# One mask for four diagonal blocks, and the row maxima subtracted in the lower half of the array

## Chip, core and metric

The kernel runs on one core of a Trainium2 chip. The metric is the device time of one execution in microseconds; a lower number is better. The names of the engines are those of the profile: PE multiplies matrices (PEld are its weight loads), DVE, ACT and POOL are the vector, scalar and GpSimd engines, SP only issues DMAs.

## What is computed

The reference is one layer over `x` [4, 512, 256] and a context [4, 512, 128]: a gated attention and then a gated mixture of experts.

```python
def _L0_xattn_ref(x, cross_input, Wk, bk, ..., Wp, bp):
    scale = 1.0 / np.sqrt(16)
    q, k, v = _heads(x @ Wq + bq), _heads(x @ Wk + bk), _heads(x @ Wv + bv)
    att = einsum('bhqd,bhkd->bhqk', q, k) * scale
    att = where(causal, att, -inf)
    y = einsum('bhqk,bhkd->bhqd', softmax(att), v)
    qc, kc, vc = _heads(x @ Wcq + bcq), _heads(ctx @ Wck + bck), _heads(ctx @ Wcv + bcv)
    y = y + einsum('bhqk,bhkd->bhqd', softmax(einsum('bhqd,bhkd->bhqk', qc, kc) * scale), vc)
    return y.transpose(0, 2, 1, 3).reshape(B, T, C) @ Wp + bp

x = x + tanh(g_xattn) * _L0_xattn_ref(layernorm(x), ctx_512, ...)
x = x + tanh(g_ffn) * _L0_ffn_ref(layernorm(x), router_w, w1, w2)   # 8 experts, top 2
```

There are 4 batches, 16 heads of 16 channels, and 512 queries and keys, so every head has one causal score matrix of 512 x 512 (here called self) and one unmasked one (cross).

## The kernel before

**Stages.** First come the projections of all four batches. For each batch PE makes 8 banks of q and k (NPT) and 4 banks of v (one for each 128 rows). ACT writes the high half of a q or k bank, DVE the low half (`s_pjlo`), and DVE alone takes the v banks out with their bias (`v_all`, L632). The attention follows, and after it the routing and the experts, which the change does not touch.

**Attention.** A batch is walked in four steps (`g`), each with four heads (`j` = 0 to 3). An odd head's q and k lie in partitions 64 to 127, an even head's in 0 to 63 (`rows_of`), so that its matmuls contract over 64 rows and use the upper or the lower half of the array. A step has eight units, `u`: four blocks of 128 keys of self and four of cross. In each unit PE makes the transposed scores of two pairs of heads (L980, one matmul a head), subtracts each query's maximum by a second matmul that picks one row of `maxrow` (L983), and multiplies the exponentials of the unit before by `v_all` (`values`, L937, fp32, four 32-column tiles side by side). ACT takes the exponential of a pair (L572), and POOL clears what lies above the diagonal (L491).

**Maximum tiles.** The maxima of a group of heads are made ahead of its step. A group has 26 tiles (NM), and each one is a bank of 512 scores that DVE reduces to row maxima in `negmax`: 16 cross tiles (L864, reduced by L681), four `self3` (queries 384 to 511, L683), four `self02` (L685 and L686) and two `self1` (L688). A self tile consists of matmuls of 64 rows (L859), and behind each one a matmul of the full array that adds the mask `future` to its last 128 columns (L861). Then `turn_max` transposes `negmax` (L885), and DVE copies the eight rows of the result twice, to partitions 0 and 64 of `maxrow` (L692, L693). The tiles of all kinds pass through a ring of three banks: PE may fill a bank only when DVE has freed the tile three places earlier (`s_free`). The order is written out by hand: the tables FIRST, SHARED and FINAL say how many tiles stand in each unit, and `cuts` how they are spread behind the first pair, the second pair and `values`. The 26 tiles of the very first group stand ahead of the attention with nothing beside them (the prologue).

**Other tiles of the ring.** `turn_self` and `turn_cross` transpose the summed output; DVE divides by the sum (L698, L704, L706) and adds the two halves into `y` (L709). `turn_y` and `project` make the output projection.

Of the kernel before, what the change touches and what calls it, by code (L numbers as in the profile page):

```python
# [14 lines left out]
P = 128  # L15
# [4 lines left out]
def flamingo_layer(nc, x, ctx_512, g_xattn, g_ffn, Wk, bk, Wq, bq, Wv, bv, Wck, bck, Wcq, bcq,  # L20
# [39 lines left out]
    def rows_of(j):  # L60
        return slice(64 * (j % 2), 64 * (j % 2) + 64)

# [13 lines left out]
    with ExitStack() as whole:  # L76
# [157 lines left out]
        s_link = sem("s_link")  # L234
        s_xa = sem("s_xa")
# [20 lines left out]
        with ExitStack() as phase:  # L256
# [25 lines left out]
            bias_row = sb("bias_row", [P, 2, C], F32)  # L282
# [12 lines left out]
            pick = sb("pick", [P, 8, P], F16)  # L295
# [3 lines left out]
            negmax = sb("negmax", [P, 2, TT, 8], F32)  # L299
# [16 lines left out]
            def store(sp, b):  # L316

                for n in range(NPT):
                    sp.wait_ge(s_pjlo, b * NPJ + n + 1)
# [10 lines left out]
            def _(sp):  # L330
# [23 lines left out]
                for n, v in enumerate((bv, bcv)):  # L354
                    sp.dma_start(bias_row[:, n, :], v.partition_broadcast(P)).then_inc(s_load, 16)
# [17 lines left out]
                sp.dma_start(tbp[:], bp.partition_broadcast(P)).then_inc(s_tbp, 16)  # L373
                load_x(1)
# [63 lines left out]
            def _(pool):  # L438
# [8 lines left out]
                pool.memset(maxrow[:], 0.0).then_inc(s_consts, 1)  # L447
# [10 lines left out]
                for h in range(2):  # L458
                    pool.affine_select(out=pick[:], in_=pick[:], compare_op=ALU.not_equal, fill=1.0,
                                       pattern=[[-1, 8], [0, P]], base=-64 * h, channel_multiplier=1).then_inc(s_consts, 1)  # L460
# [15 lines left out]
                pool.wait_ge(s_tbp, 17)  # L476
# [4 lines left out]
                pool.wait_ge(s_rowout, 1)  # L481

                def batch(b, first, last):
                    for g in range(G):
                        for u in range(4):
# [7 lines left out]
                                               channel_multiplier=-1).then_inc(s_causal, 1)  # L493
                        if g == 0 and not first:
                            pool.wait_ge(s_var2, b)
                            pool.tensor_tensor(rstd[:], var_eps[:], half_neg[:], ALU.pow).then_inc(s_rstd2, 1)
# [17 lines left out]
                batch(B - 1, False, True)  # L514

            @block.scalar
            def _(act):
# [24 lines left out]
                act.wait_ge(s_load, 16 * 15)  # L542
# [10 lines left out]
                act.wait_ge(s_pjlo, B * NPJ)  # L553
# [40 lines left out]
            def _(dve):  # L594
# [28 lines left out]
                def projected(b, n):  # L623
                    if n < NPT:
                        dve.wait_ge(s_pjhi, b * NPT + n + 1)
# [948 lines left out]
```

## Time and profile before

| | |
|---|---|
| median of 3 runs | 737.88 us (736.14 to 738.58) |
| the profiled execution | 736.16 us |
| its span in the trace | 734.4 us |
| PE busy | 611.1 us, 83% of the span |
| DVE busy | 534.8 us, 73% |
| ACT busy | 363.0 us, 49% |
| POOL busy | 232.0 us, 32% |

In the trace the projections end at about 77 us, the attention at about 528 us, and the rest belongs to the experts. The end of a matmul is modelled in these records and overlaps the next one's start, so the distance from start to start tells more than the busy time.

### The profile page before, as it was taken

What the parts mean: (1) busy time and instruction counts of PE and PEld (TensorE: products, weight loads), DVE (VectorE), ACT (ScalarE), POOL (GpSimd) and SP (SyncE); (2) the same over time, 40 slices, a digit from 0 to 9 for tenths busy, and PEclk for the clock granted to TensorE, in tenths of its full rate; (3) what the DMA queues carried; (4) which work ended last, traced back from release to release, by engine and by line L of the source; (5) the groups of instructions that cost most, each with busy time, mean ns of one, the idle gap of its engine ahead of it and who ended that gap; (6) DMA issues with size and microseconds to landing.
All of it is one profiled execution on the core that took longest, in us unless ns stands there. A gap on an engine that the chain in (4) does not pass through costs nothing. (4 is left out here: it accounts for less than half of the span.)

```text
span 734.4 us, 13551 instructions
## 1 busy us (share of the span) xinstructions
PE 611.1 (83%) x5251; PEld 304.8 (42%) x5251; DVE 534.8 (73%) x1060; ACT 363.0 (49%) x519; POOL 232.0 (32%) x266
## 2 busy tenths in 40 slices
PE   4999889999999999999999999999411678989850
PEld 2555223333333333333333333332211677878740
DVE  4787868888888878987887887931489555656527
ACT  4444025656554655545656555668141455656530
POOL 5000002122121211110220112333175588888830
PEclk9999759999999999999999999999855799999995
DMA  7899301120111310111210212100150122222229
GB/s 161 268 311 380 134 0 31 58 87 29 58 58 42 103 58 1 59 58 58 87 58 11 77 59 86 59 1 29 37 193 28 45 73 79 79 79 79 79 90 302
DMA packets 50243, 65.85 MB, mean 90 GB/s; under 512 B 6993, under 2 KB 41169, under 8 KB 50193
## 3 DMA queue, kind: packets, MB, share of 16 engines
q1 hardware_dynamic: 46448, 54.94, 22.7%
q0 software_dynamic: 3744, 10.23, 4.5%
q8 instruction: 33, 0.54, 0.3%
q14 instruction: 18, 0.14, 0.1%
HBM read 41.69 MB, written 21.89 MB: 87 GB/s over the span
## 5 line engine op out<-in xcount | busy, mean ns | idle before, releaser
L572 ACT ACTIVATE arena<-bank 128x1024 f32<-128x1024 f32 (+3 forms) x256 | 213.3, 865 | 192.4 <-PE bank L983 190.1
L681 DVE TENSOR_REDUCE negmax<-bank 128x1 f32<-128x512 f32 x256 | 160.4, 679 | 9.3 <-PE bank L864 8.6
L937 PE MATMUL bank<-arena,v_all 128*32 128x512 f32 (+3 forms) x1024 | 116.6, 527 | 1.1 <-POOL arena L491 0.7
L980 PE MATMUL bank<-q_st,k_st 64*128 64x512 f16 (+3 forms) x512 | 108.9, 346 | 2.3 <-ACT arena L572 1.7
L983 PE MATMUL bank<-maxrow,pick 64*128 64x512 f16 (+3 forms) x512 | 106.9, 340 | 0.0
L490 POOL TENSOR_TENSOR pool_tick<-half_neg 128x1 f32<-128x1 f32 x64 | 12.6, 197 | 280.4 <-ACT arena L572 280.4
L864 PE MATMUL bank<-k_st,q_st 64*128 64x512 f16 x256 | 90.1, 399 | 11.8 <-DVE negmax L681 3.3
L859 PE MATMUL bank<-k_st,q_st 64*128 64x512 f16 (+3 forms) x256 | 80.0, 312 | 3.1 <-DVE negmax L681 2.8
L1405 DVE TENSOR_TENSOR h_lo<-h,h_hi 128x512 f16<-128x512 f32 x39 | 27.0, 693 | 49.6 <-ACT h_hi L1228 49.6
L1183 POOL DMA_INDIRECT xs<-x_dram,source x39 | 57.2, 1467 | 14.8 <-issue 9.5
L1509 PE MATMUL bank<-xt,w_slot 128*128 128x128 f16 x936 | 60.1, 222 | 0.0
L861 PE MATMUL bank<-future,ident_bf 128*128 128x128 bf16 x256 | 59.8, 233 | 0.0
L864 PEld LDWEIGHTS bank<-k_st,q_st 64*128 64x128 f16 x256 | 22.0, 94 | 83.8 <-DVE negmax L681 48.9
L1194 POOL DMA_INDIRECT ys_dram<-y_sb,target x39 | 49.0, 1257 | 22.5 <-ACT y_sb L1235 13.3
L1509 PEld LDWEIGHTS bank<-xt,w_slot 128*128 128x128 f16 x936 | 55.3, 99 | 0.0
L1522 PE MATMUL bank<-w_slot,h_hi 128*128 128x256 f16 x312 | 53.2, 273 | 0.6 <-DVE h_lo L1405 0.6
L1400 DVE COPY w_slot<-arena 128x4096 f16 x39 | 48.0, 1233 | 2.1 <-issue 0.9
L861 PEld LDWEIGHTS bank<-future,ident_bf 128*128 128x128 bf16 x256 | 24.6, 96 | 52.8 <-issue 44.3
L859 PEld LDWEIGHTS bank<-k_st,q_st 64*128 64x128 f16 x256 | 24.0, 94 | 50.8 <-DVE negmax L686 11.7
L683 DVE TENSOR_REDUCE negmax<-bank 128x1 f32<-128x512 f32 x64 | 41.7, 684 | 3.9 <-PE bank L861 3.1
L1522 PE MATMUL bank<-w_slot,h_lo 128*128 128x256 f16 x156 | 42.5, 273 | 0.0
L1220 ACT ACTIVATE xt<-bank 128x512 f16<-128x512 f16 x39 | 23.2, 596 | 37.4 <-PE bank L1495 37.1
(201 smaller groups left out, 940.3 us busy)
## 6 DMA issues: line engine op xcount, KB each, us to landing
k_dram<-arena SPq DMA_DIRECT2D x32, 256.0 KB, 3.2
q_st<-q_dram SPq DMA_DIRECT2D x16, 512.0 KB, 3.9
k_st<-k_dram SPq DMA_DIRECT2D x16, 512.0 KB, 4.6
q_dram<-arena SPq DMA_DIRECT2D x16, 256.0 KB, 3.4
w_early<-in_L_ffn_w_dram SPq DMA_DIRECT2D x8, 512.0 KB, 3.7
w_in<-in_L_ffn_w_dram SPq DMA_DIRECT2D x8, 512.0 KB, 4.5
arena<-ys_dram SPq DMA_DIRECT2D x8, 512.0 KB, 7.4
arena<-in_x_dram SPq DMA_DIRECT2D x4, 512.0 KB, 5.4
```

Of the source, the lines that this page charges most:

```text
L572: act.activation(probs[:, u % 4, 2 * pair:2 * pair + 2, 0:n], bank[:, 2 * pair:2 * pair + 2, 0:n], ACT.Exp).then_inc(s_exp, 1)
L681: ins = dve.tensor_reduce(negmax[:, par, q, 4 + a:5 + a], bk_, X, ALU.max, negate=True)
L859: pe.matmul(bk_[:, to:to + width], q_st[rows_of(j), slot, 0, j // 2, q * P:(q + 1) * P], k_st[rows_of(j), slot, 0, j // 2, 0:width], start ...
L861: return pe.matmul(bk_[:, to + width - P:to + width], ident_bf[:], future[:], start=False, stop=True)
L864: return pe.matmul(bk_, q_st[rows_of(a), slot, 1, a // 2, q * P:(q + 1) * P], k_st[rows_of(a), slot, 1, a // 2, :], start=True, stop=True)
L937: last = pe.matmul(bank[32 * j:32 * j + 32, SUM_BANK, q0:T], v_all[:, b if g >= 0 else b - 1, half, kt, h:h + 32], probs[:, kt, j, 0:T - q ...
L980: pe.matmul(bank[:, j, 0:T - q0], k_st[rows_of(j), g, half, piece, kt * P:(kt + 1) * P], q_st[rows_of(j), g, half, piece, q0:T], start=Tru ...
L983: last = pe.matmul(bank[:, j, 0:T - q0], pick[rows_of(j), 4 * half + j, :], maxrow[rows_of(j), g % 2, q0:T], start=False, stop=True)
L1183: pool.indirect_dma_start(xs[:, s % RB, :], None, x2_dram[:, :], bass.IndirectOffsetOnAxis(ap=source[:, s:s + 1], axis=0)).then_inc(s_xs[s ...
L1194: pool.indirect_dma_start(ys_dram[:, :], bass.IndirectOffsetOnAxis(ap=target[:, s:s + 1], axis=0), y_sb[:, s % YB, :], None).then_inc(s_yo ...
L1509: last = pe.matmul(bank[:, 2 + par, m * P:(m + 1) * P], w_slot[:, n, 0, w, at:at + P], xt[:, par, 2 * a + k, :], start=(k == 0 and w == 0 ...
L1522: last = pe.matmul(bank[:, 4 + par, 0:C], h[:, par, m, :], w_slot[:, n, 1, w, m * C:(m + 1) * C], start=(m == 0 and h is h_hi and w == 0), ...
```

## The change

1. The self tiles are cut anew. `below31` holds the unmasked keys of query blocks 3 and 1 of a head, `below2` those of query block 2 of two heads, and `diagonal` the four diagonal blocks of two heads and two query blocks. In `diagonal` one matmul of the full array writes the mask to all 512 columns, and four matmuls of 64 rows add the scores. There are still 26 tiles. DVE reduces the parts below the diagonal into `negbelow`, and one small minimum (L723 after) joins them to the diagonal's.
2. The self tiles come first in a group, and heads are taken in the order 1, 3, 0, 2. In a pair the odd head's scores come first.
3. `negmax` has 128 columns, so that its transpose fills 128 rows, and one copy takes all of them to `maxrow`. An even head's maxima lie in rows 0 to 31 and an odd head's in rows 32 to 63, and the picking matmul contracts over those 32 rows.
4. ACT takes the v banks out, without bias. The bias of v and of cross v goes through Wp once and is added to `tbp`: eight small DMAs fetch it, DVE makes its two halves, and PE multiplies six matmuls behind the projections.
5. POOL adds the two halves of the output into `y`; DVE writes only `part`.

```diff
-            return [("cross", j, q, g) for q in range(TT) for j in range(4)] + \
-                   [("self3", j, 0, g) for j in range(4)] + [("self02", j, 0, g) for j in range(4)] + \
-                   [("self1", 0, 0, g), ("self1", 1, 0, g)]
+            return [("below31", j, 0, g) for j in (1, 3, 0, 2)] + [("below2", h, 0, g) for h in range(2)] + \
+                   [("diagonal", h, q, g) for q in (0, 2) for h in range(2)] + \
+                   [("cross", j, q, g) for q in range(TT) for j in (1, 3, 0, 2)]
...
+                    pe.matmul(bk_.rearrange("p (i n) -> p i n", i=4), ident_bf[:],
+                              future[:].unsqueeze(1).broadcast_to([P, 4, P]), start=True, stop=False)
+                    for i in range(4):
+                        row = q + i // 2
+                        last = own(a + 2 * (i % 2), row, slice(row * P, (row + 1) * P), i * P, False, i == 3)
...
-                                    for j in pair:
+                                    for j in pair[::-1]:
                                         pe.matmul(bank[:, j, 0:T - q0], k_st[rows_of(j), g, half, piece, kt * P:(kt + 1) * P],
                                                   q_st[rows_of(j), g, half, piece, q0:T], start=True, stop=False)
                                     for j in pair:
-                                        last = pe.matmul(bank[:, j, 0:T - q0], pick[rows_of(j), 4 * half + j, :],
-                                                         maxrow[rows_of(j), g % 2, q0:T], start=False, stop=True)
+                                        rows = slice(32 * (j % 2), 32 * (j % 2) + 32)
+                                        last = pe.matmul(bank[:, j, 0:T - q0], pick[rows, 2 * half + j // 2, :],
+                                                         maxrow[rows, g % 2, q0:T], start=False, stop=True)
...
-                        dve.tensor_copy(maxrow[64:72, a % 2, :], bank[0:8, at, :])
-                        ins = dve.tensor_copy(maxrow[0:8, a % 2, :], bank[0:8, at, :])
+                        ins = dve.tensor_copy(maxrow[:, a % 2, :], bk_)
...
-                            dve.tensor_tensor(part[:], o[:, :, :, 0:D], r, ALU.mult).then_inc(s_link, 1)
-                            link = link + 1
-                            dve.wait_ge(s_link, link)
-                            ins = dve.tensor_tensor(yg, yg, part[:], ALU.add)
+                            wait(dve, s_yadd, 4 * b + a)
+                            ins = dve.tensor_tensor(part[:], o[:, :, :, 0:D], r, ALU.mult)
...
+                    for t in range(TT):
+                        n = NPT + t
+                        act.wait_ge(s_pj, b * NPJ + n + 1)
+                        act.activation(v_all[:, b, :, t, 0:H * VW].rearrange("p a (h d) -> p a h d", h=H)[:, :, :, 0:D],
+                                       bank[:, 3 + n % 4, :].rearrange("p (a h d) -> p a h d", a=2, h=H),
+                                       ACT.Copy).then_inc(s_vout, 1)
...
+                pe.wait_ge(s_vout, B * TT)
+                pe.wait_ge(s_bsum, 3)
+                for k in range(KT):
+                    for w, l in ((w_hi, 0), (w_lo, 0), (w_hi, 1)):
+                        last = pe.matmul(bank[:, 0, 0:C], bias_hl[:, l, k, :], w[:, CP + k, :],
+                                         start=(k == 0 and w is w_hi and l == 0), stop=(k == KT - 1 and l == 1))
+                last.then_inc(s_brow, 1)
```

What PE has in a row. L980 and L983 are the scores and the picks of a pair of heads, L859 and L861 a self tile and its mask, L937 `values`. Before, in the last units of the first batch's first step, ahead of the turn to cross tiles:

```order
L980 MATMUL bank<-q_st,k_st 128x512 x2
L983 MATMUL bank<-maxrow,pick 128x512 x2
L859 MATMUL bank<-k_st,q_st 128x128
L861 MATMUL bank<-future,ident_bf 128x128
L859 MATMUL bank<-k_st,q_st 128x384
L861 MATMUL bank<-future,ident_bf 128x128
L859 MATMUL bank<-k_st,q_st 128x256
L861 MATMUL bank<-future,ident_bf 128x128
L859 MATMUL bank<-k_st,q_st 128x256
L861 MATMUL bank<-future,ident_bf 128x128
L937 MATMUL bank<-arena,v_all 32x512 x4
```

After the change, in the first units of the same step, with L928 for the mask and L915 for the blocks of 64 rows (L1042, L1046 and L998 are scores, picks and `values`):

```order
L1042 MATMUL bank<-q_st,k_st 128x384 x2
L1046 MATMUL bank<-maxrow,pick 128x384 x2
L928 MATMUL bank<-future,ident_bf 128x512
L915 MATMUL bank<-k_st,q_st 128x128 x4
L1042 MATMUL bank<-q_st,k_st 128x384 x2
L1046 MATMUL bank<-maxrow,pick 128x384 x2
L928 MATMUL bank<-future,ident_bf 128x512
L915 MATMUL bank<-k_st,q_st 128x128 x4
L920 MATMUL bank<-k_st,q_st 128x512
L998 MATMUL bank<-arena,v_all 32x512 x4
```

Four turns to the full array and back for two tiles have become one turn for each tile. A unit with four cross tiles on PE, before:

```order
L980 MATMUL bank<-q_st,k_st 128x512 x2
L983 MATMUL bank<-maxrow,pick 128x512 x2
L864 MATMUL bank<-k_st,q_st 128x512
L980 MATMUL bank<-q_st,k_st 128x512 x2
L983 MATMUL bank<-maxrow,pick 128x512 x2
L864 MATMUL bank<-k_st,q_st 128x512 x2
L937 MATMUL bank<-arena,v_all 32x512 x4
L864 MATMUL bank<-k_st,q_st 128x512
```

The rows of such a unit after the change are the same eight, under other line numbers; what differs is that L1046 contracts over 32 rows and that the first tile behind each pair is an odd head's. DVE's queue for one whole group, from the first batch (the group that is made in its first step), before:

```order
L681 TENSOR_REDUCE negmax<-bank 128x1 x16
L683 TENSOR_REDUCE negmax<-bank 128x1 x4
L685 TENSOR_REDUCE negmax<-bank 128x1
L686 TENSOR_REDUCE negmax<-bank 128x1
...
L688 TENSOR_REDUCE negmax<-bank 128x2 x2
L681 TENSOR_REDUCE negmax<-bank 128x1 x2
L692 CAST maxrow<-bank 8x512
L693 CAST maxrow<-bank 8x512
```

And after:

```order
L728 TENSOR_REDUCE negbelow<-bank 128x1
L729 TENSOR_REDUCE negbelow<-bank 128x1
...
L731 TENSOR_REDUCE negbelow<-bank 128x2 x2
L735 TENSOR_REDUCE negmax<-bank 128x2x2 x4
L723 TENSOR_TENSOR negmax<-negmax,negbelow 128x3x2x2
L725 TENSOR_REDUCE negmax<-bank 128x1 x16
...
L739 CAST maxrow<-bank 128x512
```

The reductions have the same columns in other cuts, one copy of `maxrow` is gone and one small minimum is new.

## Rows read from the trace of the kernel before

**Rows 1.** The page: busy time and share of the span of each engine.

```profile
PE 611.1 (83%) x5251; PEld 304.8 (42%) x5251; DVE 534.8 (73%) x1060; ACT 363.0 (49%) x519; POOL 232.0 (32%) x266
```

**Rows 2.** Windows: stretch, length, busy PE, PEld, DVE, ACT, POOL, clock, DMA, GB/s.

```profile
120.00:480.00 360.00, 345.73 (x2732) 130.51 (x2728) 303.23 (x591) 199.96 (x249) 70.28 (x119) 1.00 0.17 58
180.50:189.50 9.00, 9.00 (x67) 3.31 (x59) 5.72 (x13) 4.26 (x5) 1.36 (x4) 1.00 0.24 86
190.00:199.50 9.50, 8.42 (x76) 3.08 (x73) 8.98 (x16) 5.08 (x8) 1.57 (x4) 1.00 0.03 11
```

**Rows 3.** Waits of 120 to 480 us: total, times, longest.

```profile
DVE negmax L685 <- PE bank L861: 23.1, 42, 1.1
DVE negmax L688 <- PE bank L861: 14.0, 21, 1.1
```

**Rows 4.** Timeline from 183 us, self tiles on PE: start, length, instruction.

```profile
182.73 0.39 PE L980 MATMUL bank<-q_st,k_st 64*128 64x512 f16 x2
...
182.95 0.38 PE L983 MATMUL bank<-maxrow,pick 64*128 64x512 f16 x2
...
183.17 0.22 PE L859 MATMUL bank<-k_st,q_st 64*128 64x128 f16 x1
...
183.32 0.23 PE L861 MATMUL bank<-future,ident_bf 128*128 128x128 bf16 x1
...
183.48 0.33 PE L859 MATMUL bank<-k_st,q_st 64*128 64x384 f16 x1
...
184.50 0.23 PE L861 MATMUL bank<-future,ident_bf 128*128 128x128 bf16 x1
...
184.66 1.07 PE L937 MATMUL bank<-arena,v_all 128*32 128x512 f32 x8
```

**Rows 5.** Timeline of PE from 190 us: an odd head's tile ahead of scores.

```profile
189.87 0.39 PE L864 MATMUL bank<-k_st,q_st 64*128 64x512 f16 x1
189.87 0.28 PE L980 MATMUL bank<-q_st,k_st 64*128 64x256 f16 x1
...
190.09 0.27 PE L980 MATMUL bank<-q_st,k_st 64*128 64x256 f16 x1
```

**Rows 6.** Timeline of DVE from 187.5 us.

```profile
191.39 0.42 DVE L706 TENSOR_TENSOR part<-bank,rec 128x256 f32<-128x256 f32 x1
191.85 0.42 DVE L709 TENSOR_TENSOR y<-y,part 128x256 f32<-128x256 f32 x1
192.19 3.07 DVE L681 TENSOR_REDUCE negmax<-bank 128x1 f32<-128x512 f32 x5
195.29 0.68 DVE L692 CAST maxrow<-bank 8x512 f16<-8x512 f32 x1
195.99 0.68 DVE L693 CAST maxrow<-bank 8x512 f16<-8x512 f32 x1
```

**Rows 7.** DVE groups of 120 to 480 us: busy, mean ns, idle before.

```profile
L753 DVE TENSOR_SCALAR var_eps<-mean_var 128x4 f32<-128x4 f32 x3 | 0.5, 170 | 0.1
```

**Rows 8.** Timeline of the start: SP issues bias loads, DVE waits.

```profile
9.32 0.43 SPq L355 DMA_DIRECT2D bias_row<-in_L_xattn_bcv_dram  x1
...
14.38 0.17 DVE L646 TENSOR_SCALAR bias_col<-bias_col 128x4 f32<-128x4 f32 x1 [2.21 <-DMA g_in<-in_g_ffn_dram]
```

**Rows 9.** Waits of 10 to 120 us.

```profile
PE bank L831 <- DVE v_all L632: 2.4, 3, 0.8
...
PE bank L838 <- DVE arena L626: 0.8, 3, 0.3
```

**Rows 10.** Timeline where projections end and the prologue begins.

```profile
77.42 0.59 PE L864 MATMUL bank<-k_st,q_st 64*128 64x512 f16 x3 [1.51 <-DVE v_all L632]
```

**Rows 11.** Timeline of PE in the prologue: its self tiles, and its end.

```profile
86.35 0.61 PE L859 MATMUL bank<-k_st,q_st 64*128 64x512 f16 x1
86.89 0.29 PE L861 MATMUL bank<-future,ident_bf 128*128 128x128 bf16 x1
...
96.89 1.01 PE L885 MATMUL bank<-ident,negmax 128*8 128x128 f32 x4 [0.88 <-DVE negmax L688]
```

More of the change, by code:

```diff
@@ L61, in rows_of, with max_of @@
         return slice(64 * (j % 2), 64 * (j % 2) + 64)
+    def max_of(j, half):
+        return 32 * (j % 2) + 2 * half + j // 2
     VW = D + 1
@@ L481, in _, with add_cross @@
                 pool.wait_ge(s_rowout, 1)
+                def add_cross(g, free):
+                    pool.wait_ge(s_free, free)
+                    yg = y[:, :, g % G * 64:(g % G + 1) * 64]
+                    pool.tensor_tensor(yg, yg, part[:].rearrange("p t j d -> p t (j d)"), ALU.add).then_inc(s_yadd, 1)
                 def batch(b, first, last):
@@ L493, in batch @@
                                                channel_multiplier=-1).then_inc(s_causal, 1)
+                            if u == 2 and not (first and g == 0):
+                                add_cross(g - 1, turned(b, g - 1, 1, last))
                         if g == 0 and not first:
@@ L514, in _ @@
                 batch(B - 1, False, True)
+                n = sum(len(tiles) for g in range(G) for tiles in step_tiles(g, False, True))
+                add_cross(G - 1, ring_index(B - 1, n)[0] + 1)
             @block.scalar
@@ L649, in projections @@
                     transposed_low(b)
-                    for n in range(NPJ):
+                    for n in range(NPT):
                         projected(b, n)
@@ L660, in _ @@
                 transposed_low(B - 1)
-                for n in range(NPJ):
+                for n in range(NPT):
                     projected(B - 1, n)
-                dve.wait_ge(s_tbp, 16)
+                dve.wait_ge(s_tbp, 16 * 9)
+                dve.tensor_tensor(bias_y[:], bias_v[:, 0], bias_v[:, 1], ALU.add).then_inc(s_bsum, 1)
+                dve.wait_ge(s_bsum, 1)
+                by = bias_y[:].unsqueeze(2).broadcast_to([P, KT, P])
+                dve.tensor_copy(bias_hl[:, 0], by).then_inc(s_bsum, 1)
+                dve.wait_ge(s_bsum, 2)
+                dve.tensor_tensor(bias_hl[:, 1], by, bias_hl[:, 0], ALU.subtract).then_inc(s_bsum, 1)
+                dve.wait_ge(s_brow, 1)
+                dve.tensor_tensor(tbp[:], tbp[:], bank[:, 0, 0:C], ALU.add).then_inc(s_bsum, 1)
+                dve.wait_ge(s_bsum, 4)
                 dve.tensor_scalar(tbp[:], tbp[:], tanh_g[:, 0:1], None, ALU.mult).then_inc(s_tbp, 1)
-                dve.wait_ge(s_tbp, 17)
+                dve.wait_ge(s_tbp, 16 * 9 + 1)
                 dve.wait_ge(s_wr, 16 * KT)
@@ L817, in projections @@
                             turn(b + 1)
[L819 removed]
+                        before_b, before_n = divmod(b * NPJ + n - 4, NPJ)
+                        if before_b >= 0 and before_n < NPT:
+                            pe.wait_ge(s_pjlo, before_b * NPT + before_n + 1)
+                        elif before_b >= 0:
+                            pe.wait_ge(s_vout, before_b * TT + before_n - NPT + 1)
                         if n < NPT:
@@ L878, in tile_of @@
                     wait(pe, s_free, ring - (RING - 1))
-                    if kind in ("cross", "self3", "self02", "self1"):
+                    if kind in ("cross", "below31", "below2", "diagonal"):
                         last = scores_for_max(tile, bk_)
@@ L951, in ring_tiles @@
                             for tile in tiles:
-                                if tile[:3] == ("cross", 0, 0):
+                                if tile[:2] == ("below31", 1):
                                     loads = b + 1 if tile[3] > 1 or (first and g == 0) else b + 2
@@ L1001, in _ @@
                     ring, at = ring_index(B - 1, n + k)
-                    tile_of(B - 1, ring, at, tile)
+                    tile_of(B - 1, ring, at, tile, B)
         N = B * TT
```

108 lines of the change are left out of this document (60 added, 48 removed).

## Prediction, made before the changed kernel ran

> **What bounds the kernel now.** I read the page first: PE is busy for 83% of the span and DVE for 73% [rows 1], so the two have to be looked at by stage. The windows do that. Over 120 to 480 us, which is the steady attention, PE is busy for 345.73 of 360 us and DVE for 303.23 [rows 2]; the reader should see that neither is free. Two short windows inside it tell them apart. In 180.5 to 189.5 us, where the ring carries self tiles, PE is full (9.00 of 9.00) and DVE works 5.72. In 190 to 199.5 us, where it carries cross tiles, DVE works 8.98 of 9.50 and PE 8.42 [rows 2]. So self stretches belong to PE and cross stretches to DVE. The waits say the same: DVE waits 23.1 us for the second matmul of the `self02` tiles and 14.0 us for that of `self1` [rows 3], 37.1 us in a stretch that makes fourteen groups.
>
> The timeline shows why self tiles are dear on PE. Two matmuls of 512 columns in the two halves of the array run as one: the picks start 0.22 us behind the scores [rows 4]. So 512 columns take 0.22 us, and 128 take 0.055. But a 64-row matmul of 128 columns at 183.17 is followed by its mask at 183.32, 0.15 us later, and the mask, also 128 columns, by the next 64-row matmul at 183.48, 0.16 later; from a mask to `values` (32-column tiles) it is 0.16 again [rows 4]. Each time about 0.10 us goes that is no column. I call that a change of form: the array is being used in another cut (64 rows, all 128 rows, tiles of 32 columns), and 0.10 us passes each time. Within one form the halves are independent: at 189.87 an odd head's tile and an even head's scores start together, and the odd head's scores wait until 190.09 for their half [rows 5].
>
> **The change part by part.** *Columns on PE.* Scores, picks, `values` and tiles stream as many columns as before; 256 masks of 128 columns have become 64 of 512. No gain or loss there.
>
> *Changes of form.* I counted them in the order that PE is given, from the first maximum tile to the last `values`. Before there are 804. Afterwards there are 896, if 64 rows and 32 rows are two forms; of these, 256 lie between a pair's scores and its picks and 177 between picks and a 64-row matmul, and only 463 are of the kinds that this trace shows. No matmul of 32 rows runs before, so its price is open. It is between nothing (341 changes fewer, 34 us less on PE) and the 0.10 us of every other change (92 more, 9.2 us more on PE). I take 0.10, because all three kinds of change in [rows 4], one of rows and one of columns among them, cost it in both directions, and no row shows a change of form that is free. The masks' saving is then real, but the picks spend it and a little more: **+9.2 us**.
>
> The Trainium skill speaks to this in TensorEngine Tiling, Key Properties: changing the tiling mode, and not just the tile, drains the array, and it lists 64-row and 32-row tiling as different modes. By that rule the count is 896 and by the rows alone it may be 463; the rule would give +9.2 us on PE, the other reading -34.
>
> *DVE.* One of two copies per group goes: they start 0.70 us apart [rows 6], and there are 16, so -11.2. The add into `y` goes to POOL: `part` to add is 0.46 us [rows 6], for 15 of 16 steps, -6.9 (the last one stays on the path, below). POOL is busy for a third of the span [rows 1], and `turn_y` follows a unit later, which covers its add; uncovered it would cost some 0.6 us at each of four places. New is the minimum over 12 columns with its wait for the reduction ahead: between 0.17 us (L753, four columns [rows 7]) and the 0.46 of a linked pair; it is nearest to the first, so 0.20, 16 times, +3.2. The reductions keep their columns. DVE: **-14.9 us**. The minimum stands ahead of the first cross reduction, so PE would see it only through the ring.
>
> How these add: DVE's saving counts in cross stretches, PE's change in both. I add them in full, -5.7, with bounds of +9.2 (only PE counts) and -14.9.
>
> *Start.* The two `bias_row` loads go from SP's queue, where they stand ahead of the two `g_in` loads; one takes 0.43 us to issue [rows 8], with the gap 0.48. DVE waits 2.21 us for `g_in` there and PE for DVE, so **-0.9**.
>
> *Projections.* PE waits 2.4 us for DVE's v banks and 0.8 for its low halves behind them [rows 9]. ACT, at half load, takes the four v banks of a batch now, so these go. Against it, eight more issues (8 x 0.43 us of SP) stand ahead of the second batch's `x`; DVE wants it some banks later, and I allow 0.5: **-2.7**, between 0 and -3.2.
>
> *Bridge to the attention.* Before, PE waits 1.51 us behind the last v bank [rows 10]. Now six matmuls of 256 columns stand there (6 x 0.11) with an end of 0.17 us (0.39 less 0.22 [rows 4]) and an add of 256 columns on DVE (0.42 for as many [rows 6]), all in a row ahead of the scaled `tbp`: with the hand-overs **+1.4**.
>
> *Prologue.* Its self tiles hold PE from 86.35 us until `turn_max` has waited 0.88 us before 96.89 [rows 11], 9.7 us, and 512 columns and a change take 0.54 us there. After: six unmasked tiles at DVE's pace (3.07 us for five [rows 6], so 3.7) and four diagonal ones of 0.43 + 0.11 + 0.43 + 0.11 = 1.08 us: 8.0. I take **-1.5**.
>
> *End.* POOL's add in place of DVE's on the last step, **+0.2**.
>
> Sum: -5.7 - 0.9 - 2.7 + 1.4 - 1.5 + 0.2 = -9.2 us. The profiled execution took 736.16 us, 1.7 less than the median of the runs, so 727.0 there and **728.7 us** as a median.
>
> **The rivals.** *A: 64 and 32 rows are one form.* What speaks for it: both only cut the rows, and the rows show halves that work side by side [rows 5]. Against it: every change seen costs 0.10 us. PE then loses 341 changes, 34.1 us, and the self stretches, where DVE waited 37.1 us, shrink to DVE's pace; there only half of DVE's own saving is still to be had, 7.4. -41.5 - 3.5 (the other terms) = -45.0, or 692.8 us.
>
> *C: only the half in use pays.* The lower half waits before and after its picks, but the odd head's tile runs above meanwhile, as the halves in [rows 5] do. About half of what divides the first two cases comes back: -23.6 - 3.5 = -27.1, or 710.7 us.
>
> *D, slower: the two picks don't run together.* They now share the lower half. If they went one after the other, each of 256 pairs would cost one more stream: 160 of 0.22 us and 96 of 0.11 on average, 45.8 us, so 774.5 us. It makes the kernel slower once about a quarter of the pairs do so. For it: no row shows two matmuls in one half. Against it: four tiles of 32 columns run side by side in `values`, eight matmuls in 1.07 us [rows 4]. The Trainium skill agrees with that in TensorE: Matmul & The Clock Gate, section Why this matters for your kernels: slices of 32 rows in different row groups run concurrently; by it D doesn't come about.
>
> *Slower within my own case:* if cross stretches, where DVE bound before, are bound by PE afterwards, all 9.2 us count and DVE's 14.9 don't: 736.2 + 9.2 - 3.5 + 1.7 = 743.6 us. It decides once less than a third of DVE's saving is felt.
>
> **Chances.** My case (a change of form to 32 rows costs what the others cost) 0.48, with a range of its own of 719 to 742 us; A 0.30; C 0.15; D 0.07. About 0.3% is what a measurement of this kernel can tell from no change. Of my case 0.37 lies below that, 0.04 within and 0.07 above. Faster: 0.30 + 0.15 + 0.37 = 0.82; same 0.04; slower 0.07 + 0.07 = 0.14. The range takes in A with its error at the low end, 688, and my case at the other, 742; it leaves out D and the tails.
>
> **What would show it.** From scores (512 columns) to picks, start to start: 0.32 us is my case, 0.22 is A. From picks to an odd head's tile: over 0.3 is mine, a few ns is A or C; from the first pick to the second, a few ns against D's 0.22. DVE should wait less than 10 us for diagonal tiles, and `maxrow` should be written by one copy of about 0.68 us. PE's wait for v banks in the projections should be gone, and the first maximum tile should start 2 us earlier than 77.4. I am wrong if the form costs nothing, or if POOL's add keeps DVE or `turn_y` waiting.

## The result, and the profile after

The changed kernel takes **745.75 us** (median of 18 runs, 737.04 to 753.24) beside 737.22 us before in the same comparison (18 runs, 734.78 to 741.13). The ratio of the runs is 1.0066, 95% interval 1.0036 to 1.0096; it leaves out the runs that lie over 1.5% above the kernel's fastest, so it is smaller than that of the medians (1.0116). By either the change made the kernel slower, by about 1%. 728.7 us was predicted with a range of 688 to 742, and the measured time lies above it.

The eighteen times are of two kinds. Five have a mean granted clock of 0.924 to 0.928 and take 737.0 to 739.7 us. The other thirteen have 0.899 to 0.915 and take 743.3 to 753.2 us. The profiled execution is of the first kind: 737.06 us, against 736.16 before.

The engines' line of its page answers to [rows 1], and the windows to [rows 2]. Columns are as there.

```profile
PE 625.7 (85%) x5257; PEld 299.4 (41%) x5257; DVE 515.3 (70%) x1032; ACT 373.5 (51%) x535; POOL 241.1 (33%) x282
```

```profile
120.00:480.00 360.00, 357.07 (x2750) 124.09 (x2752) 299.32 (x585) 203.74 (x252) 78.26 (x132) 1.00 0.17 58
```

DVE has 19.5 us less to do than in [rows 1]. PE was idle for 14 of 360 us in the attention and is idle for 3 now. By this view PE bounds nearly all of it.

The timeline of PE at 203 us answers to [rows 4]; "x2" puts two matmuls of one form into a row, which begins with the first.

```profile
203.75 0.38 PE L1042 MATMUL bank<-q_st,k_st 64*128 64x512 f16 x2
204.06 0.39 PE L1046 MATMUL bank<-maxrow,pick 32*128 32x512 f16 x2
204.38 0.70 PE L920 MATMUL bank<-k_st,q_st 64*128 64x512 f16 x2
204.70 0.60 PE L1042 MATMUL bank<-q_st,k_st 64*128 64x512 f16 x2
205.23 0.39 PE L1046 MATMUL bank<-maxrow,pick 32*128 32x512 f16 x2
205.55 0.39 PE L920 MATMUL bank<-k_st,q_st 64*128 64x512 f16 x1
205.87 1.06 PE L998 MATMUL bank<-arena,v_all 128*32 128x512 f32 x8
206.86 0.60 PE L920 MATMUL bank<-k_st,q_st 64*128 64x512 f16 x2
207.40 0.66 PE L951 MATMUL bank<-ident,o_sb 128*128 128x128 f32 x4
```

Scores to picks is 0.31 us and picks to tile 0.32, where the columns alone take 0.22: going to a form of 32 rows costs about 0.10 us, and leaving it costs as much again. The two picks together take as long as one (0.39 in the row, and 3 ns from start to start). One row carries what I had not looked for: the two tiles at 206.86 hold PE for 0.54 us. They are heads of the same half of the array, and the second waits for the first: twice 0.22 us of columns, and 0.10 for the change of form behind them.

DVE around the minimum, and the projections' waits (the first answers to [rows 6], the second to [rows 9]):

```profile
199.73 0.69 DVE L735 TENSOR_REDUCE negmax<-bank 128x4 f32<-128x512 f32 x1 [0.49 <-PE bank L915]
200.53 0.17 DVE L723 TENSOR_TENSOR negmax<-negmax,negbelow 128x12 f32<-128x12 f32 x1
200.61 2.47 DVE L725 TENSOR_REDUCE negmax<-bank 128x1 f32<-128x512 f32 x4
```

```profile
PE bank L880 <- ACT v_all L573: 3.7, 3, 1.2
```

DVE's waits in 120 to 480 us, which answer to [rows 3]:

```profile
DVE negmax L735 <- PE bank L915: 19.6, 40, 1.0
DVE negmax L725 <- PE bank L920: 15.6, 57, 1.1
```

It waits for PE in both kinds of tile now; before, the wait for cross tiles was 4.9 us in the same stretch, and self tiles had nearly all of it. The bridge and the prologue, which answer to [rows 10] and [rows 11]; the lines on DVE are the add into `tbp` and its scaling:

```profile
76.37 0.27 PE L906 MATMUL bank<-w_hi,bias_hl 128*128 128x256 f16 x1 [0.73 <-issue]
...
77.22 0.42 DVE L702 TENSOR_TENSOR tbp<-tbp,bank 128x256 f32<-128x256 f32 x1 [3.13 <-PE bank L906]
77.68 0.35 DVE L704 TENSOR_SCALAR tbp<-tbp,tanh_g 128x256 f32<-128x256 f32 x1
...
78.50 0.61 PE L915 MATMUL bank<-k_st,q_st 64*128 64x384 f16 x6 [1.32 <-DVE wr_lo L710]
...
96.83 1.09 PE L946 MATMUL bank<-ident,negmax 128*128 128x128 f32 x4 [1.28 <-DVE negmax L725]
```

From the first scores to the last `values` it is 414.4 us before and 413.6 in this execution: where a loss of 9 on PE and a gain of 15 on DVE were expected, almost nothing moved.

### The profile page after: what moved, and what is told of

It is laid out like the page before. It is cut to its first block and busy times, and to the rows that moved or that the text cites. A ratio compares the mean times of both kernels' runs of the same rounds, so it can differ in the third digit from the quotient of the medians.

```text
span 735.3 us, 13605 instructions
## 1 busy us (share of the span) xinstructions
PE 625.7 (85%) x5257; PEld 299.4 (41%) x5257; DVE 515.3 (70%) x1032; ACT 373.5 (51%) x535; POOL 241.1 (33%) x282
## 5 line engine op out<-in xcount | busy, mean ns | idle before, releaser
L725 DVE TENSOR_REDUCE negmax<-bank 128x1 f32<-128x512 f32 x256 | 165.2, 684 | 21.9 <-PE bank L920 20.2
L1042 PE MATMUL bank<-q_st,k_st 64*128 64x512 f16 (+3 forms) x512 | 127.3, 346 | 0.9 <-ACT arena L608 0.8
L998 PE MATMUL bank<-arena,v_all 128*32 128x512 f32 (+3 forms) x1024 | 116.8, 528 | 0.7 <-ACT arena L608 0.5
L1046 PE MATMUL bank<-maxrow,pick 32*128 32x512 f16 (+3 forms) x512 | 90.0, 348 | 0.0
L915 PE MATMUL bank<-k_st,q_st 64*128 64x128 f16 (+2 forms) x448 | 61.2, 253 | 2.2 <-DVE wr_lo L710 1.3
L735 DVE TENSOR_REDUCE negmax<-bank 128x4 f32<-128x512 f32 x64 | 44.0, 691 | 26.4 <-PE bank L915 25.8
L1046 PEld LDWEIGHTS bank<-maxrow,pick 32*128 32x128 f16 x512 | 24.1, 91 | 75.2 <-issue 72.0
L915 PEld LDWEIGHTS bank<-k_st,q_st 64*128 64x128 f16 x448 | 26.3, 97 | 47.1 <-issue 24.8
L1042 PEld LDWEIGHTS bank<-q_st,k_st 64*128 64x128 f16 x512 | 32.5, 94 | 22.4 <-ACT arena L608 10.0
```

What stands on the lines that cost most here:

```text
L725: ins = dve.tensor_reduce(negmax[:, par, q, c:c + 1], bk_, X, ALU.max, negate=True)
L915: return pe.matmul(bk_[:, to:to + keys.stop - keys.start], q_st[rows_of(j), slot, 0, j // 2, q * P:(q + 1) * P], k_st[rows_of(j), slot, 0, ...
L998: last = pe.matmul(bank[32 * j:32 * j + 32, SUM_BANK, q0:T], v_all[:, b if g >= 0 else b - 1, half, kt, h:h + 32], probs[:, kt, j, 0:T - q ...
L1042: pe.matmul(bank[:, j, 0:T - q0], k_st[rows_of(j), g, half, piece, kt * P:(kt + 1) * P], q_st[rows_of(j), g, half, piece, q0:T], start=Tru ...
L1046: last = pe.matmul(bank[:, j, 0:T - q0], pick[rows, 2 * half + j // 2, :], maxrow[rows, g % 2, q0:T], start=False, stop=True)
```

## The experiments

All times are medians; "before" ran beside each on the same chip (736.8 to 737.7 us). Attention means the stretch from the first scores to the last `values` of the profiled execution: 414.4 us before, 413.6 after.

### Picks of 64 rows in the changed kernel

```diff
-        return 32 * (j % 2) + 2 * half + j // 2
+        return 64 * (j % 2) + 2 * half + j // 2
-                                        rows = slice(32 * (j % 2), 32 * (j % 2) + 32)
+                                        rows = rows_of(j)
```

The bases of `pick` and the columns that the minimum reads follow it.

> The changed kernel with the picks back at 64 rows in both halves (an odd head's maxima in rows 64 to 127); tiles, order, single copy, v banks and POOL's add stay changed. Theory 1 (picks of 32 rows cost a change of form each way, 433 of them, and eat what the masks save): scores to picks falls from 0.31 to 0.22 us, the attention shrinks by some 30 us, and the time is 695 to 710 us, faster than both kernels. Rival (the masks' saving isn't there, because DVE or the order of tiles holds the attention): 730 us or more.

Measured: 698.74 us (697.52 to 701.92), ratio 0.9487 (0.9459 to 0.9515); attention 375.3 us. Scores to picks, and picks to the next tile, take 0.22 us each now:

```profile
202.07 0.38 PE L1042 MATMUL bank<-q_st,k_st 64*128 64x512 f16 x2
202.29 0.38 PE L1046 MATMUL bank<-maxrow,pick 64*128 64x512 f16 x2
202.51 0.47 PE L915 MATMUL bank<-k_st,q_st 64*128 64x384 f16 x4
```

The picks' form is worth 38.3 us in the attention. 433 changes of form between picks and a neighbour are gone, 42 us at 0.097, and with them some 7 us that the order of heads costs beside them (below). Against these 49 us, PE has 12 us more of idle time than in the changed kernel, 15 of 360 us instead of 3:

```profile
120.00:480.00 360.00, 345.06 (x3017) 134.75 (x3013) 295.81 (x595) 227.42 (x287) 92.39 (x153) 1.00 0.18 60
```

267 matmuls more than in the changed kernel pass through the same window.

### Picks of 32 rows in the kernel before

```diff
-                                        last = pe.matmul(bank[:, j, 0:T - q0], pick[rows_of(j), 4 * half + j, :],
-                                                         maxrow[rows_of(j), g % 2, q0:T], start=False, stop=True)
+                                        rows = slice(32 * (j % 2), 32 * (j % 2) + 32)
+                                        last = pe.matmul(bank[:, j, 0:T - q0], pick[rows, 4 * half + j, :],
+                                                         maxrow[rows, g % 2, q0:T], start=False, stop=True)
```

> The kernel before with one edit: an odd head's maxima copied to rows 32 to 39 and every picking matmul over 32 rows. Theory 1: 256 pairs get a change of form ahead of the picks and mostly one behind, 0.095 us each, 43 us on PE, of which DVE's slack hides a part: 760 to 775 us. Rival (the change of form is hidden by waits that are there anyway): within 5 us of the kernel before.

Measured: 802.04 us (797.54 to 808.70), ratio 1.0856 (1.0806 to 1.0907); attention 485.4 us. The direction holds, and the size doesn't: the windows of the attention show the clock away from full, while PE is busy throughout (windows of 120 to 480, 195 to 245 and 250 to 330 us).

```profile
120.00:480.00 360.00, 358.36 (x2273) 115.50 (x2272) 259.13 (x491) 170.44 (x208) 56.17 (x99) 0.88 0.14 48
195.00:245.00 50.00, 50.00 (x209) 12.39 (x208) 25.17 (x46) 15.55 (x20) 5.22 (x9) 0.51 0.06 21
250.00:330.00 80.00, 79.62 (x586) 28.94 (x578) 63.25 (x128) 40.53 (x51) 14.18 (x25) 1.00 0.16 55
```

In the 50 us from 195 PE issues 4.2 matmuls in a us, in the 80 us from 250 it issues 7.3. A mean clock of 0.88 over 360 us is about 86 us at half clock, and PE loses half of them: an estimate of 43 us from that row. The attention grew by 71 us; the other 28 are near what 468 more changes of form give at 0.097 (45 us) once they have filled PE's idle time (14 of 360 us before).

### The changed kernel again

> The changed kernel once more, for its spread and its clock. Theory 2: it sits near a limit of the clock, so its runs differ in the mean granted clock (0.90 to 0.925) and with it by up to 16 us; the median is near 745 us and the trace of a long run has a longer stretch at half clock in or near the prologue. Rival: the long runs differ in something else than the clock, such as DMA waits.

Measured: 743.66 us (736.61 to 751.85), ratio 1.0054 (1.0016 to 1.0092). Five executions at a clock of 0.924 to 0.928 took 736.6 to 741.6 us, five at 0.904 to 0.915 took 745.7 to 751.9. The two kinds are the kernel's, not one comparison's.

### DVE takes the v banks out, in the changed kernel

```diff
                 def v_out(b):
                     for t in range(TT):
                         n = NPT + t
+                        dve.wait_ge(s_pj, b * NPJ + n + 1)
+                        dve.tensor_copy(v_all[:, b, :, t, 0:H * VW].rearrange("p a (h d) -> p a h d", h=H)[:, :, :, 0:D],
...
```

> The changed kernel with the v banks copied out by DVE in place of ACT (still without bias). It is read by stage: PE's wait for v banks at the start of a batch's projections, 3.7 us with ACT. If ACT is late because it reaches the v banks only behind its other work, the wait returns to some 2.4 us and the projections end 1 us earlier; if ACT is no slower than DVE there, nothing moves.

Measured in a single execution: 751.19 us at a clock of 0.908. PE's wait for v banks is as in [rows 9] again,

```profile
PE bank L883 <- DVE v_all L675: 2.4, 3, 0.8
```

and from the first matmul to the last of the projections it is 64.2 us instead of 65.4: ACT is the slower one here, by 1.2 us. But PE gets nearly all of it back as a new wait, since DVE now reaches the bias of v later: it is 4.14 us from the last v matmul to the first tile, where it was 3.14, and the first tile starts at 78.24 us instead of 78.50.

```profile
76.10 0.27 PE L909 MATMUL bank<-w_hi,bias_hl 128*128 128x256 f16 x1 [1.73 <-DVE bias_hl L703]
```

The attention took 424.2 us, and the windows show why: this is an execution of the second kind.

```profile
110.00:120.00 10.00, 10.00 (x51) 1.72 (x43) 5.40 (x10) 1.96 (x4) 1.55 (x4) 0.50 0.00 1
120.00:130.00 10.00, 10.00 (x43) 1.55 (x43) 5.54 (x9) 5.63 (x6) 1.76 (x1) 0.50 0.00 0
130.00:140.00 10.00, 10.00 (x55) 3.71 (x53) 5.92 (x14) 3.99 (x4) 0.36 (x1) 0.63 0.16 54
```

The same windows of the changed kernel's profiled execution:

```profile
110.00:120.00 10.00, 10.00 (x74) 2.39 (x74) 7.50 (x13) 4.21 (x7) 1.76 (x5) 0.84 0.00 1
120.00:130.00 10.00, 10.00 (x75) 3.41 (x73) 9.14 (x20) 7.00 (x8) 2.13 (x1) 1.00 0.16 54
```

Both enter the attention at half clock. In one it comes back before 120 us, in the other behind 130, and this costs 10.6 us of attention.

### More work for PE in the prologue, with picks of 32 and of 64 rows

```diff
+                    if n < NM:
+                        for j in (n % 2, 1 - n % 2):
+                            pe.matmul(bank[:, 2 * (n % 2) + j, :], q_st[rows_of(j), 0, 1, j // 2, 0:P],
+                                      k_st[rows_of(j), 0, 1, j // 2, :], start=True, stop=True)
```

> The changed kernel with two more 64-row matmuls of 512 columns behind each of the 26 tiles of the prologue, one in each half, into banks that nobody reads. They only keep PE working. Theory 2 (the long runs are those in which the clock, halved in the prologue, comes back late in the attention): the clock stays full, the long runs are gone, and the median falls from about 744 to 731 to 736 us. Rival (32-row picks keep the clock down by themselves, whatever comes ahead): the median stays at 742 us or more.

> The same filling on the kernel with 64-row picks (698.74 us). Its clock comes back in time in the trace, so only the half-clock stretch at the attention's start is to be had, some 10 us of PE's work at half pace: 692 to 696 us. If filling costs more than it gives (the ring waits for it): 699 to 702 us.

Measured: with 32 rows 747.47 us (737.78 to 755.25), ratio 1.0070 (1.0029 to 1.0110); with 64 rows 700.76 (695.97 to 704.63), ratio 0.9493 (0.9446 to 0.9539). The prologue ran at a clock of 0.96 (90 to 100 us) instead of 0.50. But the clock then fell all the same, and in the profiled execution with 32 rows it stayed down through 140 us:

```profile
120.00:130.00 10.00, 10.00 (x44) 1.77 (x42) 5.30 (x9) 6.10 (x7) 2.12 (x1) 0.50 0.00 0
130.00:140.00 10.00, 10.00 (x41) 3.26 (x39) 5.48 (x13) 3.58 (x4) 0.00 (x0) 0.50 0.17 54
```

A full clock in the prologue, then, does not keep the late kind away. That theory fell in this form; what a full clock at the first scores would do is not shown, since the attention still began at 0.50.

### The new self tiles alone

In the kernel before, the three kinds of self tile are replaced by `below31`, `below2` and `diagonal` with the small minimum, and they stand first in a group. Nothing else is changed: 64-row picks, two copies, DVE's add and v banks, heads in natural order.

> The kernel before with the new tiles alone: the diagonal under one mask, self tiles first, heads in the old order, 64-row picks, two copies of the maxima, DVE's add, DVE's v banks with bias. Theory 3 (DVE's savings count only where PE gives way): the masks alone bring 20 to 26 us (712 to 718 us), and the other parts, worth nothing in the changed kernel, bring the rest down to 699. Rival: DVE's savings are hidden here too, and it is already at 699 to 703 us.

Measured: 698.12 us (697.92 to 699.41), ratio 0.9483 (0.9458 to 0.9508); attention 376.2 us. This is the time of the whole change with 64-row picks (698.74). The new tiles bring all of the 39 us, where I had expected 20 to 26. Their mask, their other cuts and their place in the group are not told apart by this. In the median the single copy, POOL's add, ACT's v banks and the bias through Wp bring nothing on top, though DVE works less (295.81 of 360 us with them, 306.93 without). The next run shows that this is not so in the attention.

### The order of heads, beside 64-row picks

```diff
-            return [("below31", j, 0, g) for j in (1, 3, 0, 2)] + [("below2", h, 0, g) for h in range(2)] + \
+            return [("below31", j, 0, g) for j in range(4)] + [("below2", h, 0, g) for h in range(2)] + \
...
-                                    for j in pair[::-1]:
+                                    for j in pair:
```

> The kernel with 64-row picks, with heads in the order 0, 1, 2, 3 in tiles and pairs. With 64-row picks both halves are full behind a pair, so an odd head's tile can't run beside the picks, and the order should be worth nothing: 697 to 701 us. If the odd-first order itself were worth something, it would be slower by more than 3 us.

Measured: 698.66 us (695.19 to 702.28), ratio 0.9470 (0.9431 to 0.9509), against 698.74 with the order 1, 3, 0, 2. Beside 64-row picks the order is worth nothing that the medians show.

The profiled execution says more. It and the new tiles alone both have natural order, and both have nearly the same clock where the attention begins (windows of 100 to 120 us, the new tiles alone first):

```profile
100.00:120.00 20.00, 19.32 (x152) 6.67 (x152) 16.29 (x30) 12.45 (x16) 5.21 (x9) 0.86 0.01 2
100.00:120.00 20.00, 19.26 (x152) 6.81 (x150) 16.39 (x32) 12.12 (x16) 4.69 (x9) 0.85 0.00 1
```

The attention takes 376.2 us with the new tiles alone and 371.7 here. So by these two executions the other parts of the change are worth 4.5 us in the attention beside 64-row picks. In the second one all that stands behind the attention took 226.1 us, where the same code took 218.2 with the order 1, 3, 0, 2, so the total shows none of the gain. With the order 1, 3, 0, 2 the attention took 375.3 us, but with a clock of 0.69 in the same window: 6.5 us more at half clock, an estimate of 3.2 us. That leaves 0.4 us for the order.

### New tiles with picks of all 128 rows, and with picks of 32

```diff
-                                        last = pe.matmul(bank[:, j, 0:T - q0], pick[rows_of(j), 4 * half + j, :],
-                                                         maxrow[rows_of(j), g % 2, q0:T], start=False, stop=True)
+                                        last = pe.matmul(bank[:, j, 0:T - q0], pick[:, 4 * half + j, :],
+                                                         maxrow[:, g % 2, q0:T], start=False, stop=True)
```

> The version with the new tiles alone, its picks contracting over all 128 rows (the pick matrix names one row of 128, so nothing else changes; one copy of maxrow per group goes). The form changes around the picks stay, at 0.10 us each, 433 in the attention, and the two picks of a pair now run one after the other: 256 more streams, 0.22 us for the 160 full ones and 0.11 on average for 96, 45.8 us. Theory 1 (the form change is priced by the change, not by 32 rows): 698 + 40 + 46 = 784 us. Theory 4 (it is the gaps of the form changes that keep the granted clock down in the attention, whatever the picks' rows): half clock comes in mid attention as with 32-row picks in the kernel before, and the time is over 800. Theory 5 (it is the matmuls of 32 rows themselves, with a quarter of the array at work): the clock stays full from the prologue on, mean over 0.92, and the time is 775 to 790. Rival to theory 1: going to 128 rows is free beside tiles of 64 rows, then 745.

> The version with the new tiles alone, its picks cut to 32 rows (an even head's maxima in rows 0 to 31, an odd head's in 32 to 63), the rest as before: heads in natural order, two copies of maxrow, DVE's add and v banks. Theory 1: +38 to +43 us in the attention, so 736 to 741 in an execution whose clock comes back in time. Theory 2b (with 32-row picks the clock comes back late in some executions): median 740 to 750 with a spread of over 8 us, mean clocks from 0.90 to 0.93. If the other parts of the change (one copy, POOL's add, ACT's v banks, the order) matter beside 32-row picks, this kernel is over 6 us slower than the changed one; theory 3b (they don't): within 1% of it.

Measured with 128 rows: 757.25 us (756.25 to 757.86), ratio 1.0266 (1.0229 to 1.0302), attention 435.6 us. That is 59 us over the new tiles alone, where 86 were expected: a mask that follows picks of 128 rows changes no form, and PE's 20 us of idle time (of 360, with the new tiles alone) were used up first. The picks do run one after the other (0.61 us for two, 0.44 to the next form):

```profile
201.06 0.61 PE L993 MATMUL bank<-maxrow,pick 128*128 128x512 f16 x2
201.50 0.38 PE L877 MATMUL bank<-future,ident_bf 128*128 128x512 bf16 x1
```

All four executions have a clock of 0.929 to 0.933 and lie within 1.6 us. From the first scores to the last `values` there are 812 changes of form here, 772 in the kernel before and 449 with the new tiles alone. None of these brought the clock back late. With 32-row picks there are 882 in the new tiles and 1240 in the kernel before, where the clock fell to half again and again. So this run doesn't tell the picks' 32 rows from the larger number of changes that come with them.

Measured with 32 rows: 731.97 us (727.83 to 739.04), ratio 0.9926 (0.9889 to 0.9963), attention 407.8 us. PE is idle for 4 of 360 us, where it was for 20 with the same tiles and 64-row picks (64 rows first):

```profile
120.00:480.00 360.00, 339.52 (x2986) 128.19 (x2983) 306.93 (x618) 224.95 (x283) 80.55 (x138) 1.00 0.17 60
120.00:480.00 360.00, 355.60 (x2789) 121.04 (x2785) 311.96 (x616) 206.01 (x256) 71.58 (x125) 1.00 0.17 58
```

I had expected 740 to 750, and the time of the whole change if its other parts don't matter. It is 12 to 14 us less. Some other part of the change costs that much beside 32-row picks.

### The order of heads, beside 32-row picks

The edit is that of the order above, made in the changed kernel: first in tiles and pairs, then in the tiles alone, and the changed kernel itself beside them.

> The changed kernel with the heads of its tiles and of a pair in natural order (0, 1, 2, 3). Theory 6: with 1, 3, 0, 2 two tiles that stand together between two changes of form are heads of the same half of the array, and run one after the other (0.54 us instead of 0.32 in the traces). Worked out from the distances between 64-row matmuls, 61.3 us in the changed kernel against 55.5 with new tiles and 32-row picks in natural order, for 355 of 414 us: 6.7 us. So 737 in an execution with an early clock becomes 730, and the median of 744 to 746 becomes 735 to 739. Rival: the order costs nothing, as beside 64-row picks, and the 12 us come from the single copy, POOL's add or ACT's v banks: 743 to 746.

> As before, but a pair keeps its odd head's scores first; only the tiles are in natural order. Theory 6: it is the order of the tiles that costs, so the time is that of the kernel in natural order throughout, within 2 us (735 to 739). Rival: half of the gain needs the order in the pair too (740).

> The changed kernel itself again, beside the two, on the same chip: 743 to 746 with a spread of 737 to 753. If it is below 740 here, the comparison over chips, and with it the 12 us, is worth less than I give it.

Measured: natural throughout 730.24 us (727.41 to 738.08), ratio 0.9893 (0.9834 to 0.9951); natural tiles alone 731.33 (730.69 to 739.23), ratio 0.9954 (0.9913 to 0.9995); the changed kernel 746.44 (736.47 to 752.92), ratio 1.0057 (1.0011 to 1.0103). It is the order of the tiles, and both kernels are faster than the 735 to 739 us that I had expected. With the tiles in natural order, the timeline of PE behind `values` at the same place of the program reads:

```profile
204.11 1.07 PE L998 MATMUL bank<-arena,v_all 128*32 128x512 f32 x8
205.11 0.39 PE L920 MATMUL bank<-k_st,q_st 64*128 64x512 f16 x2
205.43 0.66 PE L951 MATMUL bank<-ident,o_sb 128*128 128x128 f32 x4
```

0.32 us for two tiles instead of 0.54, since they are heads of different halves. Over the whole attention the 779 distances from a 64-row matmul to the next one sum to 65.3 us with the order 1, 3, 0, 2 and to 57.7 with the tiles in natural order, 7.6 us less, and the attention is 8.0 us shorter (405.6). It agrees with the executions that got their clock early: 730.7 to 731.5 us with natural tiles (727.4 to 730.8 with natural pairs too) against 736.5 to 741.6, about 7 us less by the medians of each.

The other half of the 15 us is how often the clock comes late: in 25 of 38 executions of the changed kernel (clock below 0.92), and in 4 of 15 with its tiles in natural order. A median of times of two kinds jumps when the larger kind changes. By the means of all executions the order costs 11 to 13 us (744.6 against 733.5 and 731.2).

### The fastest version

The changed kernel with 64-row picks, natural order and DVE's v banks:

> The changed kernel with 64-row picks and the natural order of heads, its v banks taken out by DVE (the bias still goes through Wp). In the changed kernel PE waits 3.7 us in the projections for ACT's v banks, and with DVE's copies they were 1.3 us shorter. Expected: 1.3 us less than with ACT, 696 to 698 us; if DVE has no time for it in the prologue, no change (698 to 699).

Measured: 696.24 us (695.03 to 700.10), ratio 0.9445 (0.9397 to 0.9492). From the first matmul to the last of the projections it is 64.4 us, against 65.4 with ACT's v banks, as expected, but the wait for the bias takes it back here too: the first tile starts at 78.16 us, and at 78.26 in the kernel with ACT's v banks, 64-row picks and natural order. So DVE's v banks are not shown to be worth anything in the total. The intervals of this kernel and of the new tiles alone (0.9458 to 0.9508) overlap, so the two can't be told apart; either is over 5% below the kernel before and over 6% below the changed one.

## Why the prediction was wrong

By the runs, the way from before to after is: new tiles, -39.1 (737.2 to 698.1); 32-row picks on top, +33.9 (to 732.0); copy, adds, v banks and bias, -1.7 (to 730.2, less than the runs tell apart); order of heads, +15.5 (to 745.75). These are medians of different comparisons, with "before" within 1 us in all of them. The first three end 1.5 us from the forecast. That is no merit of the sum, since two of its terms were off by more than that in opposite directions.

**The step that failed: "Scores, picks, `values` and tiles stream as many columns as before ... No gain or loss there."** The columns are as many, but their place in the order decides which of them run side by side. I had read from [rows 5] that halves are independent, and from the difference of the order that behind each pair an odd head's tile stands, and priced neither. With 1, 3, 0, 2 two tiles that stand together are often in one half, and they took 0.54 us where two of different halves took 0.32: some 7 us in every execution. The rest of the 15.5 came by the clock, which the same order brought back late more often. The rivals had the same gap: D spoke of two matmuls in one half, but of the picks, which was refuted.

**Changes of form.** The price was right: 0.10 us in both directions, for 32 rows as for all others. So A (32 and 64 are one form, 692.8) and C (710.7) fall. The Trainium skill says in TensorEngine Tiling, Key Properties, that changing the mode drains the array; by that rule the count is 896 and not 463, and the trace agrees. The netted +9.2 was not right. Masks and picks together measured -39.1 + 33.9 = -5.2. The new tiles alone brought 5 us more than the 34.1 of 341 changes; where these come from is not shown. The picks' 433 changes are 42 us on PE, and 16 of them went into idle time that PE had once the masks were gone (20 of 360 us without them, 4 with them). Against that, the profiled attention with 32-row picks stood at half clock for 11.6 us instead of 3.5, which costs some 4 us. A term on PE alone can't be added in full over a stretch in which PE still has idle time to fill.

**DVE's -14.9 "in full".** Failed. The work did go (19.5 us less on the page), but beside 32-row picks PE bounds nearly everything and almost none of it was felt: -1.7 with all other parts. Beside 64-row picks, where PE has idle time, the same parts are worth 4.5 us in the attention. My own case for 743.6 named this ("all 9.2 us count and DVE's 14.9 don't") and gave it 0.07. That the time came within 3 us of it is luck: the +9.2 was -5.2, and the order and the clock made up for it. DVE's wait for diagonal tiles is 19.6 us, not under 10.

**Projections, -2.7.** Failed: PE waits 3.7 us for ACT's v banks, where 3.2 in all stood before [rows 9].

**Start, bridge and prologue** came near what was worked out. The start gained 1.6 us (-0.9 was said): the eighth matmul behind the transposes began at 16.53 us and begins at 14.90. But the projections end only 0.3 us earlier than before, so 1.3 of it was lost again, 0.5 of that in the longer wait for v banks. From the last v matmul to the first tile it was 1.78 us and is 3.14 (+1.4, as said). From there to the transposes of `turn_max` it was 19.5 us and is 18.3 (-1.1, where -1.5 was said). `turn_max` begins at 96.83 us, 0.06 before [rows 11]. The first tile stands 1.1 us later than 77.42, not 2 earlier.

**The clock** was in no step. The profile of the kernel before gave no sign of it, but without it the range was too narrow: thirteen of eighteen executions lie 5 to 15 us above the median of the five others (737.8).

**What stays open:** why the clock comes back late in some executions with picks of 32 rows, and why the order 1, 3, 0, 2 makes them more frequent. Shown is that the large spread goes with 32-row picks: 8.5 to 16.5 us between the lowest and the highest execution of each kernel that has them beside the new tiles (17.5 with the work added to the prologue), against 1.6 with 128 rows and 1.5 to 7.1 with 64 rows (8.7 with the added work). A full clock in the prologue doesn't prevent it. The number of changes of form alone doesn't decide it, since both orders of the tiles have 882; whether it takes part is open.

## What to carry to other kernels

Count on PE not only columns but changes of form (0.10 us each here), and bunch matmuls of one form; a small matmul between larger ones costs its form twice. Where two halves of the array run side by side, look in the printed order at each stretch between two changes of form: two neighbours in one half run one after the other there, and elsewhere other work may cover it. Where the same kernel gives times of two kinds, compare each kind with its own before the medians. Before work is taken from an engine, make sure that it will still be the one that is waited for after the other edits of the same change.

## What the runs showed of the hardware

- Two matmuls of 32 rows and 512 columns in rows 0 to 31 and 32 to 63 start 3 ns apart and take as long as one (0.39 us in the row). The Trainium skill says as much in TensorE: Matmul & The Clock Gate, Why this matters for your kernels, and the trace agrees.
- The granted clock can stay at 0.50 (1.2 of 2.4 GHz) for 20 us and more while PE is 10.00 of 10.00 us busy by the profile, and in the kernel before with 32-row picks it fell to half in the middle of the attention, with PE busy before and after. The Trainium skill says in TensorE: Matmul & The Clock Gate, in the part on the HAM clock gate, that activity releases the throttle; these windows show a busy PE that isn't released, and the measurement decides.
- A change of form costs about the same, 0.09 to 0.11 us from start to start beyond the columns at full clock, whether it goes between 64 and 32 rows (0.31 less 0.22), between 64 and 128 rows, or to tiles of 32 columns (0.16 less 0.055 in [rows 4]).
- Inside one form, two matmuls of 512 columns take 0.22 us when they lie in different halves of the array, and 0.44 when they lie in one (0.54 at 206.86 us, less the change of form behind them).
